# Attention with a gated FFN: tokens of groups 1 to 3 turned by VectorE and through memory, four banks for the first transposes, statistics and peaks moved in pairs 0, 2 and 3

**Trace summary.** One profiled execution on the slowest core, in us unless ns is written; L12 is line 12 of the kernel. 1 busy time (PEld: TensorE's weight loads), 2 busy tenths in 40 slices (PEclk: granted clock), 3 DMA queues, 4 the chain that ended last, 5 costly groups with the idle time before them and its releaser, 6 DMA issues.

```text
span 1966.8 us, 34603 instructions
## 1 busy us (share of the span) xinstructions
PE 1947.5 (99%) x10824; PEld 1694.3 (86%) x10824; DVE 1441.6 (73%) x3390; ACT 1283.4 (65%) x2975; POOL 422.4 (21%) x247
## 2 busy tenths in 40 slices
PE   8999999999999999999999999999999999999997
PEld 7888888888888888888888888888888888888886
DVE  6888877777766766766877667676687776677676
ACT  5777756666666666666666666666666666666564
POOL 1111101211531211122251121111235112211113
PEclk9999999999999999999999999999999999999999
DMA  5654364433754344444465543444446444443433
GB/s 188 188 150 147 114 177 126 123 108 110 231 157 123 116 118 120 126 135 123 119 209 153 137 124 101 120 131 123 134 125 208 138 124 137 122 115 114 136 103 97
DMA packets 215247, 267.86 MB, mean 136 GB/s; under 512 B 14529, under 2 KB 177905, under 8 KB 215153
## 3 DMA queue, kind: packets, MB, share of 16 engines
q1 hardware_dynamic: 210992, 253.05, 45.1%
q0 software_dynamic: 4160, 13.63, 2.1%
HBM read 175.01 MB, written 91.62 MB: 136 GB/s over the span
## 4 chain that ended last, share of the span: by engine, by line
PE 96%; DVE 2%; ACT 1%; DMA 1%; issue 0%; SPq 0%; DVEq 0%; POOL 0%; ACTq 0%
PE q_ps L357 12%; PE q_ps L359 12%; PE q_ps L358 12%; PE o_ps L359 6%; PE o_ps L357 6%; PE o_ps L358 6%; PE k_ps L357 6%; PE k_ps L358 6%; PE k_ps L359 6%; PE z_ps L357 4%; PE z_ps L359 4%; PE z_ps L358 3%; PE scores_ps L357 3%; PE scores_ps L359 3%; PE scores_ps L358 3%; PE k_ps L434 1%
## 5 line engine op out<-in xcount | busy, mean ns | idle before, releaser
L659 ACT ACTIVATE probs<-probs,least 128x128 f32<-128x128 f32 (+3 forms) x512 | 282.7, 553 | 236.3 <-DVE least L1118 233.9
L357 PE MATMUL q_ps<-wv_hi,xT_hi 128*128 128x256 f32 x1016 | 297.6, 293 | 0.0
L359 PE MATMUL q_ps<-wv_hi,xT_lo 128*128 128x256 f32 x1016 | 287.5, 283 | 0.0
L358 PE MATMUL q_ps<-wv_lo,xT_hi 128*128 128x256 f32 x1016 | 287.3, 283 | 0.0
L740 POOL TENSOR_TENSOR wo_lo<-raw_qk,wo_hi 128x1024 fp32r<-128x1024 f32 x32 | 76.8, 2400 | 933.6 <-ACT wo_hi L581 907.3
L740 POOL TENSOR_TENSOR wqk_lo<-raw_qk,wqk_hi 128x1024 fp32r<-128x1024 f32 x64 | 161.9, 2530 | 498.9 <-ACT wqk_hi L573 489.8
L1077 DVE TENSOR_TENSOR pT_lo<-turned,pT_hi 128x512 fp32r<-128x512 f32 x254 | 190.1, 781 | 79.7 <-ACT pT_hi L641 79.6
L675 ACT ACTIVATE probs<-probs,rowinv 128x128 f32<-128x128 f32 (+3 forms) x512 | 245.0, 555 | 0.5 <-DVE rowinv L1128 0.5
L1097 DVE STREAM_TRANSPOSE turned<-probs 128x128 f32<-128x128 f32 x762 | 235.5, 369 | 0.0
L1118 DVE CUSTOM_DVE_ANT_0 probs<-scores_ps,mask 128x128 f32<-128x128 f32 (+3 forms) x512 | 224.0, 486 | 6.7 <-issue 0.2
L357 PE MATMUL q_ps<-xT_hi,wqk_hi 128*128 128x512 f32 x512 | 206.6, 404 | 0.4 <-DVE v_lo L908 0.2
(11 more groups left out here) (154 smaller groups left out, 4493.0 us busy)
## 6 DMA issues: line engine op xcount, KB each, us to landing
turned_rows<-turned SPq DMA_DIRECT2D x127, 640.0 KB, 2.9
turned<-turned_rows SPq DMA_DIRECT2D x508, 160.0 KB, 3.3
raw_qk<-in_L_attn_W_Q_dram SPq DMA_DIRECT2D x64, 256.0 KB, 3.9
raw_qk<-in_L_attn_W_K_dram SPq DMA_DIRECT2D x64, 256.0 KB, 4.4
raw_v<-in_L_attn_W_V_dram SPq DMA_DIRECT2D x32, 512.0 KB, 5.2
raw_qk<-in_L_attn_W_O_dram SPq DMA_DIRECT2D x32, 512.0 KB, 5.0
xn<-in_L_attn_x_dram SPq DMA_DIRECT2D x9, 1024.0 KB, 9.2
gate<-in_L_attn_x_dram SPq DMA_DIRECT2D x6, 1024.0 KB, 8.2
```

The source lines that it names most:

```text
L357: nc.tensor.matmul(ps, left_hi, right_hi, start=first, stop=False, skip_group_check=True)
L358: nc.tensor.matmul(ps, left_hi, right_lo, start=False, stop=False, skip_group_check=True)
L359: return nc.tensor.matmul(ps, left_lo, right_hi, start=False, stop=last, skip_group_check=True)
L659: e = nc.scalar.activation(probs[:, cols], probs[:, cols], ACT.Exp, bias=least[:, i:i + 1], scale=-1.0, accum_out=rowsum[:, i:i + 1])
```

**Starting point.**

- time, median of 3: 1972.76 us (1968.98 to 1974.34)
- the profiled execution's own time: 1968.62 us
- its span in the profile: 1966.8 us
- TensorE busy (PE): 1947.5 us, 99%
- VectorE busy (DVE): 1441.6 us, 73%
- ScalarE busy (ACT): 1283.4 us, 65%
- GpSimd busy (POOL): 422.4 us, 21%
- granted TensorE clock, mean: 0.999 of full speed
- moved by DMA: 267.86 MB, 136 GB/s

**Reference program.**

```python
x = L0_attn_x                                  # (8, 512, 512) float32
xn = layernorm(x)                              # over the last axis
q, k, v = xn @ W_Q[h] + b_Q[h], xn @ W_K[h] + b_K[h], xn @ W_V[h] + b_V[h]   # 16 heads of 128
attn = softmax(where(causal, q @ k.T / sqrt(128), -100000.0))
s = sum over h of (attn @ v) @ W_O[h] + b_O
xq = fp8(xn / x_scale) * x_scale               # e4m3fn; x_scale from max |xn| over all tokens
wq = fp8(weight / w_scale) * w_scale
g = silu(xq @ wq.T + bias)
out = x + s * g
```

**Patch.** Four halves (two tiles each) per group are prepared ahead of the last pair, in pairs 4 to 6 of the first group and 3 to 6 of the next two. For each, VectorE normalises two tiles and transposes them within 32x32 blocks into `xres`; the SyncE queue stores this to `x_staged_rows` and loads it back, blocks in place, into `xn`. ScalarE and VectorE split it in the last pair of the group (k = 1 and 3, the last two low parts in k = 0 of the next pair). TensorE's transposes of these tokens go. As `xres` is in use, GpSimd finishes tiles 2 to 5 of a group in the first pair of the next. The token loads for the next group wait for the last low parts. The first group keeps TensorE's transposes; its first sequence uses four banks instead of two. In pairs 0, 2 and 3 some statistics, peaks and the first v projection change place or bank, and the last pair's first output projection is split by heads. Loops that hold a staging pair are unrolled. The core of the diff:

```diff
+    x_staged_rows = nc.dram_tensor("x_staged_rows", [P, 2 * D], F32).ap()
...
+        front_ps = [last_o_ps, [*o_ps, *o_ps]]
+        x_staging = xres[:].rearrange("p s d -> p (s d)").rearrange("p (q t k c) -> p q t k c", q=QB, t=2, k=KT)
+
+        def staged_x(b, t):
+
+            half = xn[:, b * TT + t // 2 * 2:b * TT + t // 2 * 2 + 2, :].rearrange("p s d -> p (s d)")
+            return half.rearrange("p (a t k c) -> p t a k c", a=QB, t=2, k=KT)[:, t % 2]
...
-            with eng.Fori(FFN_PAIR + 1, HP - 1) as n:
-                pair(n, twice=True)
+            for n in range(FFN_PAIR + 1, HP - 1):
+                pair(n, twice=True, stage=stage_of(n))
             for group in range(GROUPS - 1):
                 start = (group + 1) * HP
                 pair(start - 1, next_group=group + 1)
                 pair(start)
                 pair(start + 1)
-                with eng.Fori(start + 2, start + HP - 1) as n:
-                    pair(n)
+                if group == GROUPS - 2:
+                    with eng.Fori(start + 2, start + HP - 1) as n:
+                        pair(n)
+                else:
+                    pair(start + 2)
+                    for n in range(start + 3, start + HP - 1):
+                        pair(n, stage=stage_of(n))
...
+        def stage_of(n):
+
+            m = n % HP
+            if n < HP:
+                halves = {4: {3: 0}, 5: {3: 1}, 6: {1: 2, 3: 3}}
+            else:
+                halves = {3: {3: 0}, 4: {3: 1}, 5: {3: 2}, 6: {3: 3}}
+            return (n // HP + 1, halves[m]) if m in halves else None
...
-            steps = {(0, "after z"): range(0, 4), (1, "before k"): range(4, 6)}
+            steps = {(0, "after z"): range(0, 4), (2, "after z") if n_is_change(n) else (1, "before k"): range(4, 6)}
...
+            def turn_x(group, b, half):
+
+                count = (group - 1) * 4 + b * 2 + half
+                sp.wait_ge(x_staged, count + 1)
+                sp.wait_ge(x_back, 16 * QB * count)
+                sp.dma_start(x_staged_rows, xres[:].rearrange("p s d -> p (s d)")).then_inc(x_stored, 16)
+                sp.wait_ge(x_stored, 16 * count + 16)
+                for q in range(QB):
+                    rows = x_staged_rows.rearrange("(a k) (b c) -> k a b c", a=QB, b=QB)[:, :, q, :]
+                    tiles = xn[q * B:(q + 1) * B, b * TT + 2 * half:b * TT + 2 * half + 2, :]
+                    sp.dma_start(tiles.rearrange("p s d -> p (s d)"), rows).then_inc(x_back, 16)
...
+                    if stage is not None and k in stage[1]:
+                        turn_x(stage[0], stage[1][k] // 2, stage[1][k] % 2)
...
-                        sp.wait_ge(x_turned, next_group * GT + GT)
+                        sp.wait_ge(xT_lo_done, next_group * GT + GT)
...
             def front(b, t, count):
 
                 pe.wait_ge(xn_ready, count)
-                if t >= 2:
+                if b == 1 and t >= 2:
                     pe.wait_ge(xT_lo_done, count - 2)
                 for kt in range(KT):
-                    last = nc.tensor.transpose(o_ps[t % 2][:, kt * P:(kt + 1) * P],
+                    last = nc.tensor.transpose(front_ps[b][t][:, kt * P:(kt + 1) * P],
                                                xn[:, b * TT + t, kt * P:(kt + 1) * P], ident[:])
...
+                            if next_group is not None:
+                                pe.wait_ge(xT_lo_done, next_group * GT + TT)
...
+                        if last and k == 2:
+                            for i in range(2):
+                                project_out(0, i, count + 1 + i, heads=(0,))
+                            pe.wait_ge(z_lo_done, u)
+                            for i in range(2):
+                                project_out(0, i, count + 1 + i, heads=(1,))
+                            return
...
-                    if next_group is not None and h == 1:
-                        base = next_group * GT + b * TT
-                        pe.wait_ge(acc_done, n * 8 + 2 * k - 2)
-                        for t in range(2):
-                            front(b, t, base + t + 1)
...
-                            pe.wait_ge(xT_lo_done, next_group * GT + TT)
-                        pe.wait_ge(qk_lo_done, u * 2 + 3)
-                        project_v(1 if k < 2 else 0, h)
-                    if next_group is not None and h == 1:
-                        for t in range(2, TT):
-                            front(b, t, base + t + 1)
+                            pe.wait_ge(xT_lo_done, next_group * GT + 2)
+                        pe.wait_ge(*((v_lo_done, 2) if first and k == 0 else (qk_lo_done, u * 2 + 3)))
+                        project_v(1 if k < 2 else 0, h, z_ps if first and k == 0 else q_ps)
...
+            def split_staged_x(group, b, tiles):
+
+                if b == 0:
+                    act.wait_ge(qk_made, group * (HP * 8) - 4)
+                act.wait_ge(quant_step, (group * HP - 1) * 6 + b)
+                act.wait_ge(x_back, (group - 1) * (16 * QB * 4) + (b + 1) * (16 * QB * 2))
+                for t in tiles:
+                    tokens = xT_hi[:, :, b * SEQ + t * P:b * SEQ + (t + 1) * P].rearrange("p k (a c) -> p a k c", a=QB)
+                    nc.scalar.activation(tokens, staged_x(b, t), ACT.Copy).then_inc(xT_hi_done, 1)
...
+                    if next_group is not None and k == 1:
+                        split_staged_x(next_group, 0, (2, 3, 0, 1))
...
+                    if next_group is not None and k == 3:
+                        split_staged_x(next_group, 1, (2, 3, 0, 1))
...
+                pool.wait_ge(x_stored, (group + 1) * (16 * 4))
...
+                if group is not None and not last:
+                    pool.wait_ge(xT_lo_done, (group + 1) * GT + TT)
                 if done_group is not None:
-                    finish(done_group, range(TT, TT + 2))
+                    pool.wait_ge(xT_lo_done, (done_group + 2) * GT)
+                    finish(done_group, range(2, TT + 2))
...
-                if group is not None and not last:
-                    finish(group, range(2, TT))
...
+            def stage_x(group, b, half):
+
+                if group > 1:
+                    for stored in out_stored:
+                        dve.wait_ge(stored, (group - 1) * (GT * 8))
+                dve.wait_ge(x_loaded[b], group * 16 + b * 16)
+                dve.wait_ge(x_stored, ((group - 1) * 4 + b * 2 + half) * 16)
+                at = b * TT + 2 * half
+                for t in range(at, at + 2):
+                    normalise(t, group * GT + t)
+                for i in range(2):
+                    dve.wait_ge(xn_ready, group * GT + at + i + 1)
+                    ins = nc.vector.transpose(x_staging[:, :, i, :, :].rearrange("p q k c -> p k q c"),
+                                              xn[:, at + i, :].rearrange("p (k q c) -> p k q c", q=QB, c=B))
+                ins.then_inc(x_staged, 1)
+
+            def rest_staged_x(group, b, tiles):
+
+                done = group * GT + b * TT + (tiles[0] + 2) % TT
+                for i, t in enumerate(tiles):
+                    dve.wait_ge(xT_hi_done, done + i + 1)
+                    hi, lo = (x[:, :, b * SEQ + t * P:b * SEQ + (t + 1) * P].rearrange("p k (a c) -> p a k c", a=QB)
+                              for x in (xT_hi, xT_lo))
+                    nc.vector.tensor_tensor(lo, staged_x(b, t), hi.bitcast(F32), ALU.subtract).then_inc(xT_lo_done, 1)
...
+            token_peaks(0, 0)
...
-                    if place == "before k":
+                    if place == "before k" and (n, k) != (0, 1):
                         chunk_peaks(chunk, 0)
                         chunk_peaks(chunk, 1)
-                    if place == "before v" and n < GB:
+                    if place == "before v" and n < GB and (n, k) != (0, 1):
                         token_peaks(n, k // 2)
+                if (n, k, place) == (0, 2, "before v"):
+                    chunk_peaks(0, 0)
+                if (n, k, place) == (0, 2, "after v"):
+                    chunk_peaks(0, 1)
...
+                        rest_staged_x(n // HP, 1, (0, 1))
...
+                    stage_part("before k")
+                    if next_group is not None and k == 1:
+                        rest_staged_x(next_group, 0, (2, 3))
...
-                    def normalise_batch():
-
-                        dve.wait_ge(x_loaded[b], next_group * 16 + b * 16)
-                        for t in range(TT):
-                            normalise(b * TT + t, next_group * GT + b * TT + t)
-
-                    if next_group is not None and k == 2:
-                        normalise_batch()
+                    stage_part("after z")
+                    if next_group is not None and k == 1:
+                        rest_staged_x(next_group, 0, (0, 1))
+                    if next_group is not None and k == 3:
+                        rest_staged_x(next_group, 1, (2, 3))
```

(91 more changed lines are left out.)

18 lines of the change are left out of this document (7 added, 11 removed).

**After the run.** Change in run time: +0.27%.

The changed kernel is slower by 0.27%: the ratio to the kernel before is 1.0027, 95% interval 1.0020 to 1.0035, over 22 runs of each (medians 1976.54 us and 1969.77 us). The forecast was 1959 us.

What follows compares the result with a forecast made beforehand. The prediction took TensorE to bound the kernel: 1972.8 us less 12.6 for transposes, less 1.5 for the first group's waits and the split last projection, plus 0.5 for stalls, gives 1959.2, said as 1959 us; range 1952 to 1965.

Steps and rivals of the forecast that it cites:

- the last term: Allowance of 0.5 us for small stalls, as GpSimd's extra tiles eat its idle time before wo_lo and some before wv_lo.
- The transposes: TensorE: 128 transposes took 16.8 us, so the 96 removed are worth about 12.6 us.
- The first group and the end: Four free banks, the altered order in pair 0 and the split last projection together gain 1.5 us.
- Staging: VectorE needs some 2.6 us per pair of tiles; k_lo comes 1.5 to 2 us later, and the second memory round fits.
- Finishing four tiles instead of two: GpSimd before wo_lo, first pair of a group: 6 to 9 us per tile eats 4.04 us idle and some of wv_lo's slack.
- The slack: Idle time taken as cover: VectorE 1.19 us before k_lo, GpSimd 4.04 us, TensorE's 2.9 us of v's projection before k_lo.
- The strongest way to the other side: At three group changes, token loads collide with turned weights and late wqk_lo stalls TensorE: about 7 us each, 1980 us; slower 0.03.

**Why the prediction was wrong.**

The forecast was 1959 us, a gain of 13.6 us, from 12.6 us of TensorE's transposes and 1.5 us elsewhere, less 0.5 us for small stalls. The kernel takes 1976.54 us, 0.27% more than before. The step that failed is the last term: the 0.5 us for stalls measured 16.0 us, all of it in the first units after each of the three changes of group (four at most). The figures by unit are read from one profiled execution of each kernel; there the change costs 4.6 us, against 6.8 us between the medians.

**The main cause** is that two rows of work beside TensorE, which the kernel before covered, are no longer ready when TensorE reaches the first units of a group. One is the round of the turned attention weights through memory, delayed by the tokens of the group after next: 2 MB loaded just as the new group begins. With these loads moved a pair and two units later, and nothing else changed, the kernel took 1966.20 us, a ratio of 0.9970 to the kernel before against 1.0027 for the change. The store of the turned weights in the first unit fell from 6.6 to 3.1 us, and the loss at the three changes from 16.0 to 9.4 us, by 6.6 us. The other is GpSimd's last step for the finished group. It stands ahead of the weights' low parts in GpSimd's program, runs beside VectorE's work, and its transfers run beside the turned weights. With that step left out (times gate, plus residual, load and store, for three groups, whose output is then missing) the ratio is 0.9928 and the loss 6.3 us, 9.7 us less. The token loads still delayed the store then, to 7.4 us, so the two parts are separate costs, and the second is the larger in the traces.

**The transposes: right in kind, 20% too large.** 128 of them showed 16.8 us of busy time, so the 96 that went were put at 12.6 us. The change gained 10.1 us in the three last pairs. Where nothing else disturbs the last pairs, as in the kernel with the later token loads, 10.5 us are gained, 0.109 us for each and not 0.131.

**The first group and the end: about right.** 1.5 us were counted for the four banks, the altered order of pair 0 and the split last projection. 1.96 us are gained by unit 16 (of 128), and 0.6 us lost again at the end of the program, which leaves 1.3 us.

**Staging: right that it is covered, its size too small.** Normalising and turning a half of two tiles was put at 2.6 us of VectorE and one more round through memory per unit, both covered. It took 1.89 + 1.29 = 3.18 us, and TensorE lost nothing in any of those units.

**GpSimd: right work, wrong reach.** Finishing four tiles instead of two ahead of wo_lo, the low part of the output weights, was said to eat the 4.04 us of idle time there and some of that before wv_lo, the low part of the v weights. It did eat the 4.04 us. Missed was that the same work slows VectorE at the moment its result is needed: pT_lo, the low part of the turned attention weights, took 3.66 us after the first change, and 4.75 us in the kernel with later loads, where 1.45 us is usual. The Trainium skill, "GPSIMD Engine Reference", "Specifications", says that GpSimd's interfaces to SBUF are shared with VectorE, with contention for instructions that have two inputs in SBUF. The trace agrees: pT_lo and xT_lo read two such tiles and stretched, and without GpSimd's step pT_lo stayed at 1.45 us. Missed as well was that GpSimd's transfers of a tile, 256 KB each way, delay the turned weights: in the second unit after the first and the second change they were issued 0.9 and 0.3 to 0.4 us ahead of the store, which took 4.9 us both times; after the third, 2.6 and 2.0 us ahead, and it took 3.2 us. With the token loads moved away it still took 5.0 us at the change where these transfers came just ahead of it. But putting tiles 2 and 3 back into the old pair and dropping GpSimd's waits for the tokens' low parts (xT_lo) did not help (1.0036), as wo_lo and wv_lo then ran beside the tokens' low parts and stretched those from 1.28 to 3.49 us.

**The slack was counted at the old pace.** At the first change TensorE reaches the first unit of the group 5.4 us earlier than before, while the token loads and GpSimd's row keep their times: the loads were issued at 509.64 us against 510.54, and wqk_lo, the low part of the q and k weights, began at 506.06 against 505.58. At the other two GpSimd's row is late as well: wqk_lo began 1.3 and 0.5 us after the first unit did, where before it began 5.4 and 5.2 us ahead of it, although the last pair gained only 3.2 and 3.5 us. Waits that had been covered came into the open, among them three for wqk_lo (4.3 us). They are a symptom: making wqk_lo ahead of the two tiles before it ended them and brought 1.0063, with waits for wv_lo instead.

**A stall costs more than its wait.** Behind a wait of 3.4 us for pT_lo TensorE's granted clock was 0.57 over 4 us, near the lower level of 1.2 GHz, and the unit lost 5.0 us. The waits around the changes sum to 12.6 us, the loss to 16.0 us. No price was put on that.

The strongest way to the other side had been named: token loads that collide with the turned weights and GpSimd's late wqk_lo, 7 us at each change and 1980 us. The loss came at 5.3 us each on average, with more in it than the two causes named. The chance given to it (0.03 for slower) was too small. What stays open is how much of the loads' harm comes from their later place within the unit (4.7 us after its start instead of 0.2 at the first change) and how much from TensorE's lead alone: the store took 5.0 to 5.9 us in the kernel before too, with 0.7 us of wait at the first change and none at the others. That was not tried, nor was GpSimd's arithmetic taken away without its transfers.

**What to carry to other kernels.**

Where the bounding engine is 99% busy, work taken from it in one stage brings it earlier to the next one, so list every deadline there (buffers, transfers, other engines' rows) and subtract the gain from its slack; here a saving of 3.5 us per stage, behind a lead of 1.9 us, met rows with less than that to spare, and 16.0 us were lost. Bulk loads that nobody needs for several stages belong away from a round through memory that another engine waits for: moved by one pair and two units, they turned 1.0027 into 0.9970. Before reordering an engine's work to end a wait, see which deadline the displaced work then misses: making wqk_lo first ended 4.3 us of waits and raised the loss from 16.0 to 24.1 us.

**What the runs showed of the hardware.**

- A store of 640 KB that took 3.1 to 3.2 us with the token loads moved away took 6.6 to 6.9 us when 2 MB of loads had been issued 5.7 us before it (after the change, at all three changes of group).
- The same store took 4.9 us when GpSimd had issued a store and a load of 256 KB 0.9 and 0.3 to 0.4 us ahead of it, and 3.2 us when they came 2.6 and 2.0 us ahead (second unit after the first two changes of group and after the third).
- Two VectorE operations pT_lo (128x512, two fp32 inputs each) that take 1.45 us took 4.75 us beside GpSimd's work, more than three times as long (later token loads, third change). Two xT_lo took 3.49 us instead of 1.28 beside GpSimd's two subtractions alone, with no transfer issued by it meanwhile (GpSimd's order put back).
- A wait of 2.2 us (later token loads, third change) was followed by a window of 4 us at a granted clock of 0.61, one of 3.4 us (the change, second change of group) by 0.57. Both lost more than the wait: 3.7 and 5.0 us in the unit.
- 96 fp32 128x128 transposes removed gave 10.5 us, 0.109 us each, where their busy time said 0.131 (last pairs of the kernel with later token loads).
